# Keeping the difference in PSUM for ScalarE's units too, and summing 16 units without a fold

## The diff under test

Odd units from the third of a chunk on now also take the last same-parity unit's integers out of PSUM. This needs a table of its step for each of the first 14 shrinks; the tables take the place of the query weights `WQ1`, whose load is moved behind the last unit, ahead of the load of `EU`. Sixteen units (31, 33, ... 61, those next to which GpSimd squares a hidden tile) aren't folded: VectorE sums 64 elements of each block directly out of `qd`, and ScalarE's reuse of that buffer waits for this sum.

```diff
-        stepN = cut(6 * KI + 256, CH // 2, BF16).rearrange("p (j c) -> p j c", j=NS // 2)
+        stepN = WQ1[:, :, :].rearrange("p k c -> p (k c)").bitcast(BF16).rearrange("p (j c) -> p j c", j=NS)
...
+        def whole(g):
+            return g - 2 in FFN1_UNIT
+        def folds(g):
+            return sum(not whole(i) for i in range(g + 1))
...
+            sp.wait_ge(s["reduced"], NU)
             sp.dma_start(WQ1[:, :, :], wq1.rearrange("(n p) c -> p n c", p=P)).then_inc(ld["wq1"], 16)
-            sp.wait_ge(s["reduced"], NU)
             sp.dma_start(EU[:, :, :], e_up.rearrange("(n p) d -> p n d", p=P)).then_inc(ld["eu"], 16)
...
                 pool.wait_ge(s["squared"], g + 1)
+                if not whole(g):
+                    ... the waits and the fold, as before
...
-                kept = j >= 2 and not on_act(g) and not on_act(g - 2)
+                kept = j >= 2 and on_act(g) == on_act(g - 2)
...
-                        pe.matmul(to[half], stepN[:, j // 2 - 1, :], qr[:, (g - 2) % QDEEP, cols[half]], start=False,
+                        pe.matmul(to[half], stepN[:, j - 2, :], qr[:, (g - 2) % QDEEP, cols[half]], start=False,
                                   stop=False, skip_group_check=True)
...
                 if g >= 3:
-                    act.wait_ge(s["folded"], g - 2)
+                    if whole(g - 3):
+                        act.wait_ge(s["reduced"], g - 2)
+                    else:
+                        act.wait_ge(s["folded"], folds(g - 3))
...
             def sum_error(g):
-                dve.wait_ge(s["folded"], g + 1)
-                dve.tensor_reduce(err[:, g // NS % 2, :, g % NS], qf(g), AX.X, ALU.add
-                                  ).then_inc(s["reduced"], 1)
+                if whole(g):
+                    dve.wait_ge(s["squared"], g + 1)
+                    squares = blocks(qd[g % 3])
+                else:
+                    dve.wait_ge(s["folded"], folds(g))
+                    squares = qf(g)
+                dve.tensor_reduce(err[:, g // NS % 2, :, g % NS], squares, AX.X, ALU.add).then_inc(s["reduced"], 1)
...
-            for j in range(0, NS - 2, 2):
-                dve.tensor_scalar(stepN[:, j // 2, :], ident[:, :], -STEPS[j] / GRID, None, ALU.mult)
+            for j in range(NS - 2):
+                sign = 1.0 if on_act(j) else -1.0
+                dve.tensor_scalar(stepN[:, j, :], ident[:, :], sign * STEPS[j] / GRID, None, ALU.mult)
```

More of the change, by code:

```diff
@@ L330, in _ @@
                 pool.wait_ge(s["squared"], g + 1)
[L331 to L336, removed]
+                if not whole(g):
+                    if g >= DEEP:
+                        pool.wait_ge(s["reduced"], g - DEEP + 1)
+                    if g == QF_LATE:
+                        pool.wait_ge(s["edT_t"], EROWS // 2)
+                    sq = qd[g % 3].rearrange("p (b n) -> p b n", b=NBLK)
+                    pool.tensor_tensor(qf(g), sq[:, :, 0:32], sq[:, :, 32:64], ALU.add).then_inc(s["folded"], 1)
                 if g % NS == 12 and g // NS + 1 < NCH:
```

## What the kernel has to compute

```python
TURBO_BLOCK_SIZE = 64; QMAX = 15
SHRINKS = np.linspace(0.4, 1.0, 16)
def mse_quant_dequant(w):                      # w_fc (1024 x 256), w_proj (256 x 1024)
    wb = w.reshape(O, I // 64, 64)
    amax = jnp.max(jnp.abs(wb), axis=-1, keepdims=True)
    base = jnp.maximum(amax, 1e-08) / QMAX
    for s in SHRINKS:
        scale = base * s
        deq = jnp.clip(jnp.round(wb / scale), -QMAX, QMAX) * scale
        err = jnp.sum((deq - wb) ** 2, axis=-1, keepdims=True)
        upd = err < best_err
        best_err = jnp.where(upd, err, best_err)
        best_scale = jnp.where(upd, scale, best_scale)
    return jnp.clip(jnp.round(wb / best_scale), -QMAX, QMAX) * best_scale
def _L0_ffn_ref(x, w_fc, w_proj):
    h = jnp.maximum(turbo_linear(x, w_fc), 0.0)
    return turbo_linear(h * h, w_proj)
def _L1_ffn_ref(x, Wq, keys, e_down, e_up):
    q = (x @ Wq).reshape(b, t, H, 2, DK)       # Wq is WQ1 in the kernel
    ...
```

## The kernel as it stood

| | before |
|---|---|
| time, median of 3 (lowest to highest) | 453.34 us (451.8 to 455.67) |
| the profiled execution | 452.77 us, span 451.0 us, granted clock 0.924 |
| TensorE, VectorE, ScalarE, GpSimd busy | 372.2, 334.8, 248.1, 164.0 us |
| GpSimd's fold (L336), 64 times | first start 15.4 us, last 175.1 us |
| GpSimd's square of a hidden tile (L319), 16 times | first start 103.9 us, last 172.9 us; median 1.48 us |
| matmul of a copied part (L515) | 144 instructions, 46.9 us busy |
| load of the expert weights `EU`, 2 MB | 8.1 us from issue to landing |

### Profiler output for the unedited kernel

The page is one execution under the profiler, slowest core; times in us unless marked ns, Lnnn a source line. Parts: engine busy times, 40 slices in busy tenths (PEclk is TensorE's granted clock), DMA queues, the critical chain, the costliest instruction groups (busy, mean ns, idle before and its releaser), DMA issues.

```text
span 451.0 us, 8463 instructions
## 1 busy us (share of the span) xinstructions
PE 372.2 (83%) x3278; PEld 277.3 (61%) x3278; DVE 334.8 (74%) x870; ACT 248.1 (55%) x371; POOL 164.0 (36%) x203
## 2 busy tenths in 40 slices
PE   2987897689979997997469959979899789996467
PEld 1554664345434456996357848858688677885356
DVE  4998599957995975367866976597868799569830
ACT  4889959778868982017545454665565754020000
POOL 3355844478979996000010132060502324011000
PEclk9998999869999999998759969999899998999598
DMA  9910000000000002400000000000000000000000
GB/s 265 362 61 2 0 0 1 0 1 1 0 1 1 0 0 55 134 1 1 0 2 1 1 1 1 1 14 1 13 0 15 1 15 1 13 1 3 12 15 12
DMA packets 11144, 11.42 MB, mean 25 GB/s; under 512 B 608, under 2 KB 10592, under 8 KB 11104
## 3 DMA queue, kind: packets, MB, share of 16 engines
q1 hardware_dynamic: 11104, 10.88, 7.6%
HBM read 9.83 MB, written 1.05 MB: 24 GB/s over the span
## 4 chain that ended last, share of the span: by engine, by line
PE 40%; DVE 25%; ACT 12%; POOL 11%; issue 10%; DMA 1%; POOLq 0%; DVEq 0%; ACTq 0%
PE pair L729 11%; PE pair L693 8%; POOL arena L336 7%; PE pair L555 5%; PE pair L664 4%; PE pair L715 3%; POOL arena L319 3%; DVE arena L1232 2%; PE pair L677 1%; DVE i L1431 1%; PE pair L515 1%; PE pair L393 1%; ACT arena L1063 1%; DVE arena L1227 1%; DVE arena L1506 1%
## 5 line engine op out<-in xcount | busy, mean ns | idle before, releaser
L336 POOL TENSOR_TENSOR arena<-arena 128x512 f32<-128x512 f32 x64 | 91.1, 1434 | 53.0 <-ACT arena L940 21.4
L729 PE MATMUL pair<-EU,arena 128*128 128x256 f32 x256 | 62.0, 400 | 11.4 <-DVE arena L1512 9.3
L693 PE MATMUL pair<-arena,EDT 128*128 128x256 f32 x256 | 60.3, 385 | 4.0 <-ACT arena L1071 4.0
L729 PEld LDWEIGHTS pair<-EU,arena 128*128 128x128 f32 x256 | 50.9, 202 | 18.8 <-DVE arena L1506 11.5
L377 POOL TENSOR_TENSOR arena<-arena 128x512 f32<-128x512 f32 x20 | 26.1, 1327 | 90.6 <-ACT arena L1063 90.6
L1232 DVE TENSOR_REDUCE arena<-arena 128x16 f32<-128x512 f32 x64 | 42.7, 678 | 20.7 <-POOL arena L336 20.6
L515 PE MATMUL pair<-QP,nidentr 128*128 128x512 f32 x144 | 46.9, 450 | 13.1 <-ACT arena L937 10.4
L693 PEld LDWEIGHTS pair<-arena,EDT 128*128 128x128 f32 x256 | 47.2, 190 | 11.6 <-ACT arena L1071 5.4
L515 PEld LDWEIGHTS pair<-QP,nidentr 128*128 128x128 f32 x144 | 27.1, 203 | 25.6 <-issue 18.0
L940 ACT ACTIVATE arena<-pair 128x1024 f32<-128x1024 f32 x32 | 33.4, 1043 | 13.9 <-PE pair L522 13.9
L522 PE MATMUL pair<-arena 128*128 128x512 fp8e4 x128 | 40.3, 398 | 0.0
(11 more groups left out here) (195 smaller groups left out, 649.7 us busy)
## 6 DMA issues: line engine op xcount, KB each, us to landing
arena<-in_L_ffn_e_down_dram SPq DMA_DIRECT2D x1, 2048.0 KB, 12.2
EU<-in_L_ffn_e_up_dram SPq DMA_DIRECT2D x1, 2048.0 KB, 8.1
arena<-in_L_ffn_w_fc_dram SPq DMA_DIRECT2D x2, 512.0 KB, 5.3
X<-in_x_dram SPq DMA_DIRECT2D x1, 1024.0 KB, 6.0
arena<-in_L_ffn_w_proj_dram SPq DMA_DIRECT2D x1, 1024.0 KB, 13.7
GUW<-in_fside_BxS2xS_dram SPq DMA_DIRECT2D x1, 1024.0 KB, 11.5
out_dram<-arena SPq DMA_DIRECT2D x8, 128.0 KB, 2.2
CTX<-in_ctx_dram SPq DMA_DIRECT2D x1, 512.0 KB, 4.9
```

Of the source, the lines that this page charges most:

```text
L336: pool.tensor_tensor(qf(g), sq[:, :, 0:32], sq[:, :, 32:64], ALU.add).then_inc(s["folded"], 1)
L693: last = pe.matmul(bk2(4 + i % 2)[:, r, :], EDT[:, k, at:at + P], xT4[:, b % 2, k, :], start=(k == 0), stop=(k == 1))
L729: last = pe.matmul(bk2(7)[:, n, :], PR[:, n, e, :], EU[:, e, :], start=(e == 0), stop=(e == EROWS - 1))
```

## Expected

GpSimd and TensorE were taken to bind the search's second half, with VectorE the bound after the change; 6 us there plus 3 in the first half less 2 of costs gave 7 us, so 446 us, range 438 to 453.

## Measured

Faster: a run takes 1.1% less time than it did.

The changed kernel takes 448.66 us (447.92 to 451.73, 5 runs) against 452.69 us for the kernel before in the same comparison; the ratio is 0.9892, with a 95% interval of 0.986 to 0.9924. It is faster by 4.0 us in the medians, where 7 had been forecast; the interval of the ratio takes in gains of 0.8 to 1.4%.

The account below looks back on a forecast made before the run.

Parts of the forecast that it names:

- Both engines bound the second half: Second half of the scale search: GpSimd busy 18.0, 17.5 and 20.0 of three 20 us stretches, TensorE 20.0, 15.3 and 20.0.
- VectorE thus becomes the bound: Second half of the search: with 7.4 us more work VectorE needs 68 or 69 us, so the half shrinks 5 to 8.
- The price of a whole sum: VectorE in the search: about 1.14 us per whole sum against 0.68 folded, 16 x 0.46 = 7.4 us more.
- 61 had been estimated: VectorE's work before the change: 49.3 us in three late search stretches plus an estimated 12 to 177 us.
- The way to no gain that was named: Search: ScalarE's buffer reuse waits for VectorE's sum behind 5 us bursts, VectorE starves, 456 us; slower by over 1%: 0.09.
- the 6 us for the second half: Second half of the search: gain taken as 6 us, from an expected shrinkage of 5 to 8 us.
- 3 us in the first half: First half of the search: shorter matmuls between two of ScalarE's squares give perhaps 3 us.
- 1 us for seven more step tables: Before the first units of the search: making seven more step tables costs about 1 us.
- Up to 1 us for the expert weights behind the query weights: At the end: expert weights load after query weights, landing shortly before TensorE needs them; costs up to 1 us.
- 6 + 3 - 2 = 7: Whole kernel: second-half gain 6, first-half gain 3, less 2 for tables and late load, 7 us faster.

## Looking back

### Why the prediction was right in direction and in range, and too large

**The main cause.** The change is faster by 4.0 us (448.66 against 452.69 us) because it relieves the second half of the search, which GpSimd's folds and squares had filled, and what limits that gain is a new wait: ScalarE may write one of its three buffers again only after VectorE has summed it whole, and that sum stands in VectorE's order behind the choosing and quantising of the chunk before. That the folds must go is shown: keeping the difference in PSUM alone gave 451.19 us (ratio 0.9967, interval up to 1.0006), with the last two chunks of the search as long as before (69.5 against 69.9 us); with both parts the ratio was 0.9892. The new wait is shown too: with two more buffers for the squares from unit 32 on the same kernel took 446.21 us, ScalarE's wait for the sums fell from 8.8 to 0.9 us, and the last two chunks took 61.9 us, against 67.9 to 69.8 in three profiles with three buffers. Two more buffers with every unit folded gave nothing (0.9961 against 0.9967). What the shorter TensorE adds is open. Summing 16 units whole alone gave 451.69 us (0.9976, up to 1.0005), which speaks for a need of both parts; but in its profile the last choice started at 175.07 us, about as with both (175.00, 174.26 and 174.89 in three profiles, against 177.14 before), and it lost 2.3 us only in one stretch at the end of the program, where the same 224 matmuls took 16.7 in place of 14.4 us.

**Both engines bound the second half: right for GpSimd, and not shown for TensorE.** With TensorE's copies gone but the folds kept, GpSimd stayed busy for 66.1 of the last two chunks' 69.5 us. With the folds gone but all the copies kept, the last chunk took 31.3 us, in place of 29.7 with both changes, and yet the last choice started within 0.8 us of where it did with both parts. And with six of the odd units copying anew (about 5.7 us of matmuls) the time was the same, ratio 0.99 against 0.9892.

**"VectorE thus becomes the bound", needing 68 or 69 us: wrong, and this step failed.** The price of a whole sum was near enough: 1212 ns against 679 for a folded one, 16 x 0.53 = 8.5 us where 7.4 had been taken. But VectorE's work didn't grow by it: from 100 us to the last choice it was busy for 59.1 of 75 us, and for 59.0 of 77 us before, where 61 had been estimated. The prediction did name what was missing, that VectorE's own instructions get quicker beside an emptier GpSimd, and priced it at "a little". Its clip to fp8 fell from 1047 to 847 ns, 32 of them from 33.4 to 27.0 us, so that VectorE's whole load rose by 2.1 us only (334.8 to 336.9). The Trainium skill, in "SBUF — State Buffer", section "Who interferes with whom", says that a `tensor_scalar` of VectorE can enter a two-port mode, in which it and GpSimd's instructions keep each other from a shared port pair for a whole instruction, while `tensor_reduce` never contends on trn2. With that the trace agrees: the clip got 200 ns quicker, and the folded sum stayed at 678 and 679 ns. VectorE came near to being the bound, 56.8 of 61.9 us, only when ScalarE's wait had been taken away.

**The way to no gain that was named: the mechanism was there, and it was not priced in the sum.** The prediction put ScalarE's wait for the sum behind VectorE's bursts into its strongest counter-case, with 456 us as its time, and left it out of the 6 us for the second half. It took 8.8 us in six waits, the longest 1.91 us; the time did not rise, but 2.5 us (the median with five buffers against that with three) of what the change could have given went there, and 6.0 us of the last two chunks' length in the profiles (61.9 against 67.9 us). From the first choice to the last it took 112.3 us before and 110.6 and 108.3 us in two profiles of the whole change (the second with the loads' wait moved): 2 to 4 us, where 6 had been taken. The last two chunks alone took 69.9 us before and 69.8 and 67.9 us in these two.

**3 us in the first half: wrong.** The first choice started at 64.8 us before and at 64.4 us after, and at 66.0 us in the kernel that differed only in where TensorE waited for the loads. With the shorter matmuls alone the second choice started at 107.1 us, against 107.3 before. They gave 0.5 us at best. From 20 to 60 us ScalarE was busy for 36.3 of 40 us before and for 36.4 after, while TensorE fell from 33.6 to 30.3; the prediction itself said that the chain there runs through ScalarE and VectorE, and still booked 3 us.

**1 us for seven more step tables: right in size, and made up again.** The tables took 1.98 us in place of 1.03, and VectorE's next long piece of work began at 16.09 instead of 15.23 us; by its first sum both kernels stood at the same place (19.96 and 19.93 us), since the clip between took 0.66 instead of 1.50 us.

**Up to 1 us for the expert weights behind the query weights: about right at its place.** The load of the expert weights landed 11.2 us after its issue instead of 8.1, and TensorE idled for it for 1.09 us; with the wait moved to the first use TensorE started 0.8 us earlier counted from the last choice. The whole kernel didn't show it (448.88 us), and the interval of about 1.4 us to either side can't decide.

So the sum 6 + 3 - 2 = 7 went wrong in its two gains, by 2 to 4 and by about 3 us, and its costs were small ones. That the time lay in the range says little: 438 to 453 us took in the 452.69 us of the kernel before as well. What is left open is the share of TensorE's clock: in the profiled execution it was granted at half (1.2 GHz) from 132 to 138 us, and the third chunk took 40.1 us against 38.1 in the kernel with six units copying anew, where it stayed at full.

### What to carry to other kernels

When a stage between producer and consumer is taken out (here the fold), the consumer inherits its second duty, to set the buffer free; if the consumer works in bursts, add buffers: two more took 2.5 us off here, and no other number was tried. When an engine that was full is relieved, look at the order in which the others wait, for the next bound need not be an engine at all. When a part of a change shows no gain, compare its profile stage by stage: here 2.3 us went in the last 20 us of the program, which the change does not touch. And don't book a saving on an engine that the chain doesn't visit: 3 us were booked so, and 0.5 us at best came.

### What the runs showed of the hardware

With 25 us of GpSimd's folds gone and the shorter matmuls, VectorE's fp32-to-fp8 clip was 19% quicker (1047 to 847 ns on average, median 926 to 693), while its reductions of 128x512 did not change (678 and 679 ns). With only the 16 folds gone its average was 931 ns and its median 694, with only the shorter matmuls 1015 and 815 ns. Moving 16 passes over 128x1024 onto VectorE cost its total only 2.1 us with both parts, and 2.3 us with only the folds gone (337.1 against 334.8 us).

TensorE's clock differed between executions of nearly the same work: in the windows from 132 to 138 us it was granted at 0.50 in the changed kernel, 0.72 in the one with the loads' wait moved, and 1.00 in the six others. In the two with less than full clock TensorE had been busy for 3.58 of the 6 us before, in the six others for 4.16 (only the whole sums) to 6.00 us (only the kept difference). But that last kernel, and the one with five buffers and every unit folded, had their fall just earlier. With only the kept difference:

```profile
120.00:126.00 6.00, 1.95 (x8) 0.65 (x7) 5.86 (x8) 2.66 (x3) 4.71 (x5) 1.00 0.00 0
126.00:132.00 6.00, 6.00 (x21) 3.00 (x22) 6.00 (x8) 3.89 (x5) 4.87 (x4) 0.72 0.01 1
```

And a thin stretch did not always cost the clock: the kernel before was busy for 3.31 of 6 us from 120 to 126 us and the changed one for 3.79 from 168 to 174 us, and both were granted the full clock in the next 6 us. That is one profile of each of eight kernels; the falls fit an engine that loses its clock after a thin stretch, and no run here tells it from chance.
